# Mixture-of-experts kernel on Trainium2: the experts' second product with weights stationary and tokens moving, in three fp32r products

**Profiler page.** One profiled execution on the slowest core, in us unless ns is written; L12 is line 12 of the kernel. 1 busy time (PEld: TensorE's weight loads), 2 busy tenths in 40 slices (PEclk: granted clock), 3 DMA queues, 4 the chain that ended last, 5 costly groups with the idle time before them and its releaser, 6 DMA issues. The chain is left out here.

```text
span 2990.9 us, 36426 instructions
## 1 busy us (share of the span) xinstructions
PE 2301.8 (77%) x12128; PEld 1519.5 (51%) x12128; DVE 1411.3 (47%) x3210; ACT 741.5 (25%) x944; POOL 619.5 (21%) x575
## 2 busy tenths in 40 slices
PE   1568888888799623999994578888889822899997
PEld 0234544445578522888884123322333322688886
DVE  6555556654454433223222677777777323232321
ACT  0012222224221110222220014444445501122221
POOL 2000000000122036244431200000000025344442
PEclk9889999999899855999997769999999955899999
DMA  4444444430100241233323534443341061233321
GB/s 127 79 59 60 60 65 65 65 58 9 57 14 21 102 70 23 54 70 98 62 51 84 95 43 57 63 64 54 55 64 23 6 159 24 50 81 67 94 56 21
DMA packets 164790, 181.83 MB, mean 61 GB/s; under 512 B 35710, under 2 KB 155678, under 8 KB 160160
## 3 DMA queue, kind: packets, MB, share of 16 engines
q1 hardware_dynamic: 134432, 150.14, 25.3%
q0 software_dynamic: 30208, 29.73, 6.6%
HBM read 122.58 MB, written 61.21 MB: 61 GB/s over the span
## 5 line engine op out<-in xcount | busy, mean ns | idle before, releaser
L553 DVE TENSOR_REDUCE b_row_max<-banks 128x1 f32<-128x512 f32 x512 | 331.5, 687 | 95.1 <-PE banks L665 84.6
L474 ACT ACTIVATE b_probs<-banks 128x1024 f32<-128x1024 f32 x256 | 255.3, 1024 | 308.4 <-PE banks L699 305.8
L665 PE MATMUL banks<-b_k_stack,b_q_stack 96*128 96x512 bf16 x512 | 196.8, 414 | 54.5 <-DVE b_row_max L553 49.2
L550 DVE TENSOR_REDUCE a_row_max<-banks 128x2 f32<-128x512 f32 (+1 forms) x256 | 155.7, 622 | 173.3 <-PE banks L660 164.7
L1164 PE MATMUL banks<-n_fc,n_hidT 128*128 128x256 f32 x1024 | 225.3, 381 | 1.5 <-ACT n_hidT L1064 0.9
L1164 PE MATMUL banks<-m_fc,m_hidT 128*128 128x256 f32 x1024 | 225.3, 381 | 1.5 <-ACT m_hidT L1064 0.9
L474 ACT ACTIVATE a_probs<-banks 128x1024 f32<-128x1024 f32 x128 | 129.8, 1024 | 357.6 <-PE banks L693 357.4
L1164 PEld LDWEIGHTS banks<-n_fc,n_hidT 128*128 128x128 f32 x1024 | 193.2, 190 | 31.1 <-ACT n_hidT L1064 5.5
L1164 PEld LDWEIGHTS banks<-m_fc,m_hidT 128*128 128x128 f32 x1024 | 193.2, 190 | 31.1 <-ACT m_hidT L1064 5.5
L1152 PE MATMUL banks<-n_rowsT,n_fc_parts 128*128 128x512 f32 x768 | 182.9, 398 | 2.0 <-DVE n_rowsT L1075 2.0
L1152 PE MATMUL banks<-m_rowsT,m_fc_parts 128*128 128x512 f32 x768 | 182.2, 397 | 2.0 <-DVE m_rowsT L1075 2.0
(11 more groups left out here) (225 smaller groups left out, 3505.2 us busy)
## 6 DMA issues: line engine op xcount, KB each, us to landing
m_fc<-in_fc SPq DMA_DIRECT2D x16, 1024.0 KB, 7.3
n_fc<-in_fc SPq DMA_DIRECT2D x16, 1024.0 KB, 7.1
qk_parts<-a_parts SPq DMA_DIRECT2D x32, 384.0 KB, 2.5
a_q_stack<-qk_parts SPq DMA_DIRECT2D x96, 128.0 KB, 7.0
a_k_stack<-qk_parts SPq DMA_DIRECT2D x96, 128.0 KB, 10.9
qk_parts<-b_parts SPq DMA_DIRECT2D x32, 384.0 KB, 2.5
b_q_stack<-qk_parts SPq DMA_DIRECT2D x96, 128.0 KB, 4.9
b_k_stack<-qk_parts SPq DMA_DIRECT2D x96, 128.0 KB, 8.2
```

Source lines behind the costliest of these rows:

```text
L474: act.activation(probs[:, r % 2, s, :], psum[:, 2 + 2 * (n % 2):4 + 2 * (n % 2), :].rearrange("p a c -> p (a c)"), ACT.Exp, scale=SCALE).t ...
L550: ins = dve.tensor_reduce(row_max[:, i, h:h + 2], scores, AX.X, ALU.max)
L553: ins = dve.tensor_reduce(row_max[:, i, h:h + 1], psum[:, k % 2, :], AX.X, ALU.max)
L665: ins = pe.matmul(bank, q_stack[0:SROWS, s, n % UPT, i * P:(i + 1) * P], k_stack[0:SROWS, s, n % UPT, :], start=True, stop=True)
```

**Timings so far.**

| what | value |
| --- | --- |
| time, median of 3 runs | 2992.24 us (2991.74 to 2992.46) |
| the profiled execution's own time | 2992.98 us |
| its span | 2990.9 us |
| TensorE (PE) busy | 2301.8 us, 77% of the span |
| VectorE (DVE) busy | 1411.3 us, 47% |
| ScalarE (ACT) busy | 741.5 us, 25% |
| GpSimd (POOL) busy | 619.5 us, 21% |
| second product, L1164, matmuls of both layers | 2 x 225.3 us busy |
| first product, L1152, matmuls of both layers | 182.9 and 182.2 us busy |

**Reference program.**

```python
x = x + attn_a(layernorm(x), ...)
x = x + ffn(layernorm(x), gate_w, fc1_w, fc1_b, fc2_w, fc2_b)
x = x + attn_b(layernorm(x), ...)
x = x + ffn(layernorm(x), gate_w, fc1_w, fc1_b, fc2_w, fc2_b)

def ffn(x, ...):                      # K = 2, E = 8, cap = 1024
    scores = softmax(xf @ gate_w.T); topv, topi = top_k(scores, K)
    gates = topv / sum(topv)
    ...                               # place of each pick in its expert; picks past cap are dropped
    de = disp.reshape(E, cap, Dm)     # the rows of each expert
    h = relu(einsum('ecd,ehd->ech', de, fc1_w) + fc1_b)
    eo = einsum('ech,ehd->ecd', h, fc2_w) + fc2_b
    gathered = eo.reshape(E * cap, Dm)[flat_idx]
    out = sum(gathered * (gates * w)[:, :, None], axis=1)
```

**Modification.**

`fc2` is split by VectorE into two fp32r parts, as `fc1` already is. ScalarE writes a high fp32r copy of each hidden block after its Relu, and VectorE writes the remainder. The second product takes `fc2` parts (128 x 128) as stationary and 512 tokens of the hidden parts as moving, in three products, into banks 6 and 7 with the output features on the partitions. ScalarE adds the bias on the way out of these banks into `outT`. TensorE transposes `outT` back to rows, into banks 0 and 1, after the second hidden block of the next step's first product. VectorE multiplies these rows by the weights, which replaces its bias addition. `bias2` is loaded in a transposed, smaller form. The group of four steps is now written out at the start and at the end, with a loop of two in between.

```diff
@@ -963,7 +963,7 @@
         fc1 = sb("fc1", [P, 2, KD, EH])
         fc2 = sb("fc2", [P, 2, KE, D])
         bias1 = sb("bias1", [P, NE, KE])
-        bias2 = sb("bias2", [P, NE, D])
+        bias2 = sb("bias2", [P, NE, KD])
         bias_in, fc_in = pr.sem("bias_in"), [pr.sem("fc_in0"), pr.sem("fc_in1")]
         scattered = pr.sem("scattered")
         gate = sb("gate", [P, KD, NE])
@@ -980,18 +980,35 @@
         rows_in = sb("rows_in", [P, 2, TPS, D])
         fc1_parts = sb("fc1_parts", [P, 2, 2, KD, EH], F32R)
         rowsT = sb("rowsT", [P, 2, KD, SEG], F32R)
-        hidT = sb("hidT", [P, KE, SEG])
+        fc2_parts = sb("fc2_parts", [P, 2, 2, KE, D], F32R)
+        hidT = sb("hidT", [P, 4, SEG])
+        hid_parts = sb("hid_parts", [P, 2, KE, SEG], F32R)
+        outT = sb("outT", [P, KD, SEG])
         rows_out = sb("rows_out", [P, 2, TPS, D])
         picks_in, empty_rows, picked = pr.sem("picks_in"), pr.sem("empty_rows"), pr.sem("picked")
         first_found = pr.sem("first_found")
         rows_loaded = [pr.sem("rows_loaded0"), pr.sem("rows_loaded1")]
         rows_turned, rowsT_high, rowsT_ready = pr.sem("rows_turned"), pr.sem("rowsT_high"), pr.sem("rowsT_ready")
-        fc1_high, fc1_ready = pr.sem("fc1_high"), pr.sem("fc1_ready")
-        up_done, hid_ready, down_done = pr.sem("up_done"), pr.sem("hid_ready"), pr.sem("down_done")
-        biased, out_ready = pr.sem("biased"), pr.sem("out_ready")
+        fc_high, fc_ready = pr.sem("fc_high"), pr.sem("fc_ready")
+        up_done, hid_done, hid_high, hid_ready = (pr.sem("up_done"), pr.sem("hid_done"), pr.sem("hid_high"),
+                                                  pr.sem("hid_ready"))
+        down_done, outT_ready, out_turned, out_ready = (pr.sem("down_done"), pr.sem("outT_ready"),
+                                                        pr.sem("out_turned"), pr.sem("out_ready"))
         out_added = [pr.sem("out_added0"), pr.sem("out_added1")]
         passed = pr.sem("passed")
         weight_of = picks[:, 1, :, 1].bitcast(F32)
+        def wait_past(eng, sem, value):
+            if type(value) is not int or value > 0:
+                eng.wait_ge(sem, value)
+        def all_groups(eng, group):
+            group(0, False, True)
+            with eng.Fori(1, NE // 2 - 1) as it:
+                group(it, True, True)
+            group(NE // 2 - 1, True, False)
         with nc.Block() as block:
             @block.sync
@@ -1010,7 +1027,7 @@
                 with sp.Fori(0, NE // 2 - 1) as it:
                     for s in range(2):
-                        sp.wait_ge(biased, it * 8 + 4 * s + 6)
+                        sp.wait_ge(fc_ready, it * 4 + 2 * s + 2)
                         load_expert(it * 2 + s + 2, s)
             @block.gpsimd
@@ -1054,16 +1071,29 @@
             @block.scalar
             def _(act):
-                act.wait_ge(bias_in, 32)
-                with act.Fori(0, NE // 2) as it:
+                def group(it, earlier, more):
                     for c in range(4):
                         n = it * 4 + c
+                        bias_row = bass.ds(it * 2 + c // 2, 1)
                         for m in range(KE):
                             act.wait_ge(up_done, n * KE + m + 1)
+                            wait_past(act, hid_ready, n * KE + m - 3)
                             act.sem_inc(passed, 1)
-                            act.activation(hidT[:, m, :], psum[:, 2 + m % 4, :], ACT.Relu,
-                                           bias=bias1[:, bass.ds(it * 2 + c // 2, 1), m:m + 1].rearrange("p a b -> p (a b)"),
-                                           ).then_inc(hid_ready, 1)
+                            act.activation(hidT[:, m % 4, :], psum[:, 2 + m % 4, :], ACT.Relu,
+                                           bias=bias1[:, bias_row, m:m + 1].rearrange("p a b -> p (a b)"),
+                                           ).then_inc(hid_done, 1)
+                            act.wait_ge(hid_done, n * KE + m + 1)
+                            act.activation(hid_parts[:, 0, m, :], hidT[:, m % 4, :], ACT.Copy).then_inc(hid_high, 1)
+                        for h in range(KD):
+                            act.wait_ge(down_done, n * KD + h + 1)
+                            act.sem_inc(passed, 1)
+                            act.activation(outT[:, h, :], psum[:, 6 + h, :], ACT.Identity,
+                                           bias=bias2[:, bias_row, h:h + 1].rearrange("p a b -> p (a b)"),
+                                           ).then_inc(outT_ready, 1)
+                act.wait_ge(bias_in, 32)
+                all_groups(act, group)
             @block.vector
             def _(dve):
@@ -1075,44 +1105,59 @@
                         dve.tensor_tensor(rowsT[:, 1, k, :], psum[:, k, :], rowsT[:, 0, k, :].bitcast(F32),
                                           ALU.subtract).then_inc(rowsT_ready, 1)
-                def split_fc1(e, s, loads):
-                    dve.wait_ge(fc_in[s], loads * 32)
-                    for k in range(KD):
-                        ins = dve.tensor_copy(fc1_parts[:, s, 0, k, :], fc1[:, s, k, :])
-                    ins.then_inc(fc1_high, 1)
-                    dve.wait_ge(fc1_high, e + 1)
-                    for k in range(KD):
-                        ins = dve.tensor_tensor(fc1_parts[:, s, 1, k, :], fc1[:, s, k, :],
-                                                fc1_parts[:, s, 0, k, :].bitcast(F32), ALU.subtract)
-                    ins.then_inc(fc1_ready, 1)
-                def group(it, more):
+                def split(whole, parts, e, s, which):
+                    whole = whole[:, s].rearrange("p a b -> p (a b)")
+                    parts = parts[:, s].rearrange("p q a b -> p q (a b)")
+                    for k in range(2):
+                        half = slice(k * EH, (k + 1) * EH)
+                        ins = dve.tensor_copy(parts[:, 0, half], whole[:, half])
+                    ins.then_inc(fc_high, 1)
+                    dve.wait_ge(fc_high, e * 2 + which + 1)
+                    for k in range(2):
+                        half = slice(k * EH, (k + 1) * EH)
+                        ins = dve.tensor_tensor(parts[:, 1, half], whole[:, half], parts[:, 0, half].bitcast(F32),
+                                                ALU.subtract)
+                    ins.then_inc(fc_ready, 1)
+                def lower(n, m):
+                    dve.wait_ge(hid_high, n * KE + m + 1)
+                    dve.tensor_tensor(hid_parts[:, 1, m, :], hidT[:, m % 4, :], hid_parts[:, 0, m, :].bitcast(F32),
+                                      ALU.subtract).then_inc(hid_ready, 1)
+                def weigh(n, s, uses):
+                    wait_past(dve, out_added[s], uses * 16 * TPS)
+                    for i in range(TPS):
+                        if i % 2 == 0:
+                            dve.wait_ge(out_turned, n * 2 + i // 2 + 1)
+                        ins = dve.tensor_scalar(rows_out[:, s, i:i + 1, :],
+                                                psum[:, i // 2, (i % 2) * D:(i % 2 + 1) * D
+                                                     ].rearrange("p (o d) -> p o d", o=1),
+                                                weight_of[:, bass.ds(n * TPS + i, 1)], None, ALU.mult)
+                    ins.then_inc(out_ready, 1)
+                def group(it, earlier, more):
                     for c in range(4):
                         n = it * 4 + c
-                        if c == 0:
-                            split_fc1(it * 2 + 1, 1, it + 1)
-                        elif c == 2 and more:
-                            split_fc1(it * 2 + 2, 0, it + 2)
+                        for m in range(KE):
+                            lower(n, m)
+                            if m == 1 and (earlier or c):
+                                weigh(n - 1, (c - 1) % 2, it * 2 + (c - 1) // 2)
                         if more or c < 3:
                             turned(n + 1)
-                        dve.wait_ge(out_added[c % 2], (it * 2 + c // 2) * 16 * TPS)
-                        for o in range(2):
-                            dve.wait_ge(down_done, n * 2 + o + 1)
-                            for i in range(2):
-                                ins = dve.tensor_tensor(rows_out[:, c % 2, 2 * o + i:2 * o + i + 1, :],
-                                                        psum[:, 6 + o, i * D:(i + 1) * D].rearrange("p (o d) -> p o d", o=1),
-                                                        bias2[:, bass.ds(it * 2 + c // 2, 1), :], ALU.add)
-                            ins.then_inc(biased, 1)
-                        dve.wait_ge(biased, n * 2 + 4)
-                        for i in range(TPS):
-                            ins = dve.tensor_scalar(rows_out[:, c % 2, i:i + 1, :], rows_out[:, c % 2, i:i + 1, :],
-                                                    weight_of[:, bass.ds(n * TPS + i, 1)], None, ALU.mult)
-                        ins.then_inc(out_ready, 1)
```

(65 more changed lines are left out.)

**Forecast.** TensorE was taken to set the time in the expert layers. From 2992 us, 49 come off for the steps, 8 are added at the layers' starts and 3 at their ends: 2954 us, range 2942 to 2972.

**Outcome.** Change in run time: -2.5%.

The kernel went from 2992.35 us to 2917.31 us (medians of four runs each, 2904.0 to 2930.13 after). The ratio is 0.9748, 95% interval 0.9715 to 0.9782, so about 75 us faster. The profiled execution took 2916.43 us, its span is 2914.5 us. The forecast was 2954 us in 2942 to 2972.

The account below looks back on a forecast made before the run.

Parts of the forecast that it names:

- TensorE sets the length of a step: Expert layers: TensorE runs back to back, a step about 25.9 us, 32 times in the kernel.
- fall a little behind: ScalarE in a step: two passes of 0.69 us against a block each 1.36 us, covered by slack and transposes.
- The second product would take the time of the first: Expert step: 48 matmuls of 128x512, as in the first product, so 11.1 us in place of 13.7.
- The split of fc2 ahead of the picks: Start of an expert layer: VectorE's split delays the picks by 3.9 us, 8 us in both layers.
- The longer tail: End of an expert layer: ScalarE's bias, eight transposes and weighing take about 1.5 us longer, 3 us in both.
- The way to slower: New handoffs stop TensorE in three places of a step, 0.7 us each: step 26.5 us, kernel 3022; chance of slower 0.06.
- the saving of a step: Expert step: net 1.6 us less, or 1.5 with some pauses, 32 times, 49 us.
- the transposes back: Expert step: eight transposes of the result cost what the eight of the rows cost, 1.03 us.
- 0.1 us of pauses: Expert step: some pauses between groups, taking the net saving from 1.6 to 1.5 us.

**Why the prediction was wrong: the time fell twice as far.**

**The main cause.** The experts' second product became shorter because three fp32r products replace one fp32 product; turning it round is incidental. In the trace the product falls from 13.73 to 10.99 us a step. A step gets 2.74 us shorter by it, 0.32 us by a wait that is gone ahead of it, and 0.10 us by the first product, and 0.79 us longer by the eight transposes that turn the result back: 2.37 us in all. Turned round but kept in fp32 it took 13.34 us, and the kernel 2998.5 us, no faster than before (ratio 1.0006, 0.9978 to 1.0035). In fp32r but in the old orientation it took 11.60 us, and the kernel 2916.5 us, the same as the change within the noise (ratios 0.9733 and 0.9748), although it loads the 1 MB bias array early, as the kernel before does. So fp32r is worth 2.1 to 2.4 us a step, the orientation 0.4 to 0.6 us, less than the 0.79 us that its transposes back cost. The 16 fp32 matmul calls of a step show as 32 records of 0.417 us (13.34 / 32), 0.83 us a call, where three fp32r matmuls of the same size take 3 x 0.229 = 0.69 us. The Trainium skill, "FP8 and Floating Point Precision", section "TensorE Precision Notes", says that true fp32 takes four passes through the array; the trace agrees in kind, as a call costs 0.83 / 0.229 = 3.6 fp32r matmuls.

**The condition.** The second product now waits for the hidden blocks one by one. With a single wait for all eight put back, the ratio to the kernel before was 0.9906 in place of 0.9748, about 47 us more, and the two stretches of the steps were 60 us longer: the second product began 1.7 us later in each step, behind ScalarE's two passes and VectorE's remainder, and a step was 25.3 us in place of 23.6.

**What held in the forecast.**
- TensorE sets the length of a step, before and after; the granted clock of the steps' stretches was 0.98 in both. The lines are these, of the second layer before:

```profile
2557.20:2990.90 433.70, 416.01 (x1912) 353.31 (x1912) 107.90 (x216) 88.24 (x128) 161.93 (x120) 0.98 0.29 62
```

and after; the columns are the window, its length, then PE, PEld, DVE, ACT and POOL busy, the clock, the DMA share and GB/s:

```profile
2519.00:2914.50 395.50, 378.90 (x1784) 315.54 (x1784) 203.03 (x308) 190.59 (x288) 174.58 (x119) 0.98 0.31 62
```

  VectorE's and ScalarE's work about doubles and stays off the path as long as the hidden blocks are waited for one by one. ScalarE did not fall a little behind, as the forecast had it: Relu and copy took 0.72 + 0.64 us from start to start, TensorE's pace of 1.36 us a block.
- The second product would take the time of the first: forecast 11.1 us, measured 10.99.
- The split of fc2 ahead of the picks would cost 3.9 us a layer: measured +4.1 and +4.6 from the cleared row buffer to the first matmul.
- The longer tail, forecast at 1.5 us a layer: measured 1.3, 4.1 us in place of 2.8 from the last product to the first addition.
- The way to slower, three stops of 0.7 us a step at the new handoffs, did not occur: in the steps no wait of TensorE at them shows. The coarser wait made one such stop, of 1.7 us, and even then the kernel was faster than before (ratio 0.9906).

**What failed, first: the saving of a step.** The forecast had 1.5 us a step, 49 us in all. A step of the trace became 2.4 us shorter (25.96 to 23.59), and the two stretches of the steps, with what follows the last of them, 77 us, where the forecast had 49 - 3 = 46. The terms of a step were mis-sized in four places, all on one side:
- the transposes back were charged 1.03 us, the span of their group, which includes the modelled end of the last one; from start to start they take 0.79;
- the wait of 0.32 us ahead of the old second product, in which the last hidden block was still missing, was counted as part of the path that stays; waiting block by block removed it;
- 0.1 us of pauses was added for which no row stood, and the trace has none;
- 0.1 us each came from the second product (10.99 for 11.1) and the first (11.02 for 11.12).

Together 0.24 + 0.32 + 0.1 + 0.1 + 0.1 = 0.86 us, 28 us over 32 steps, of the 31 us between 77 and 46. The forecast also charged the transposes back in all 32 steps and once more in each tail, which is 2 us of the rest.

**What failed, second: a step that was left out.** The change also shrinks the bias array from 1 MB to 8 KB, and the forecast gave its load no term. It was queued ahead of the row stores that the routing waits for. In the profiled executions the two routings became 20 us shorter. With only this load moved out of the way in the kernel before, the kernel went from 2991.9 to 2979.0 us (ratio 0.9962, 0.9946 to 0.9978), so 11 us, 7 to 16, are shown to be its doing. The rest of the 20 is no more than the routings vary by from trace to trace: without the load they took 138 to 143 us in the first layer and 140 to 144 us in the second.

28 us of mis-sized steps and 11 us of routing make 39 us, against 37 us between the forecast of 2954 us and the measured 2917 us, whose own interval is about 10 us to either side. So close an agreement is in part luck: between the two profiled executions the steps gave 31 us more than forecast and the routing 20, and the attention layers, which the change does not touch, took 13 us back. What stays open is why 1 MB delays the stores by more in some runs than in others: the wait in the first layer was 19.5 to 26.5 us with the load ahead and 15.9 to 21.4 us without it. The Trainium skill, "DMA: Bandwidth & Descriptors", section "Issuing engines are not separate DMA queues", says that transfers run on the same 16 DMA engines and interleave, whichever engine issued them. SyncE issued all of these, so no run here shows the part on the issuing engine; what the traces show is that the wait for a store grew with the bytes queued ahead of it, from 18.0 us in the change to 27.6 us before, in the second layer.

**What to carry to other kernels.**

Where TensorE is the limit and a product is in fp32, try three fp32r products before a new orientation: here they gave 2.1 to 2.4 us a step and the orientation 0.4 to 0.6. The splits have to fit on other engines, and the consumer has to wait block by block. Take what a group of pipelined instructions costs from the start of one group to the start of the next, and look for waits in the old path (the brackets of the timeline) before calling it fixed. Read every changed array for the transfers that it shortens, also where they are far from the change: a bulk load that nobody waits for can stand ahead of a store that somebody does.

**What the runs showed of the hardware that was not expected.**

- Matmuls of 256 moving columns, each with its own 128x128 block of weights in fp32r, ran at 0.121 us, against 0.229 us for 512 columns, so only 6% was lost in a product (11.60 for 10.99 us). The records of the weight loads there are 0.192 us long on average, longer than a matmul's share; they overlap each other and fill the product from end to end (185.4 us busy in a layer, 16 x 11.60 = 185.6).
- ScalarE's Relu and its copy behind it, chained on one engine through a semaphore, started 0.72 us apart with 0.69 us of work, so the dependency cost 0.03 us.
- A 1 MB load that landed 5.2 us after its issue, ahead of 8 MB of weights and running sum in the same queue, went with a longer wait for a later store of that queue: in the kernel before, moving it away shortened the wait by 6.6 us in the second layer and 10.3 us in the first (27.6 to 21.0 and 26.5 to 16.2 us). Added to the change it lengthened the wait by 8.8 and 4.4 us.
